# A value slot's second half fetched in two quarters, with query and key weights laid out in quarters

## The edit

The query and key weights are stored on the host in four quarters of 256 output columns instead of two halves of 512, so that a quarter of the slot holds the weights of two heads. The matmuls read their weights there; the number, shapes and order of the matmuls stay. The second half of V3 is no longer one transfer of 2 MB behind the fourth quarter of the projection. It is two transfers of 1 MB, one behind the third quarter and one behind the fourth. Both count on the same semaphore, so all later waits on that semaphore ask for 16 more.

```diff
+QUARTERF = SLOTF // 4
+AFTER_Q = NSLOT + PREFIX.index("q")
...
+        def quarter(k, n):
+            return ring[:, (4 * (k % NSLOT) + n) * QUARTERF:(4 * (k % NSLOT) + n + 1) * QUARTERF].rearrange("p (k n) -> p k n", k=KC)
...
         def half_ready(eng, k, h):
-            eng.wait_ge(ld_half[2 * (k % NSLOT) + h], 16 * (k // NSLOT + 1))
+            eng.wait_ge(ld_half[2 * (k % NSLOT) + h], 16 * (k // NSLOT + 1 + (h == 1 and k % NSLOT == AFTER_Q % NSLOT and k >= AFTER_Q)))
...
                 for h in range(2):
+                    if k == AFTER_Q and h == 1:
+                        for n in (2, 3):
+                            sp.wait_ge(pe["qkv"], n + 1)
+                            sp.dma_start(quarter(k, n), wv_w[int(kind[1:]), :, n * QUARTERF:(n + 1) * QUARTERF]
+                                         .rearrange("p (k n) -> p k n", k=KC)).then_inc(ld_half[2 * (k % NSLOT) + h], 16)
+                        continue
                     if k >= NSLOT:
                         sp.wait_ge(*released(k - NSLOT, h))
...
                         ins = te.matmul(bank[:, 4 + n % 2, (h % 2) * TOK:(h % 2 + 1) * TOK],
-                                        half[2 * (k % NSLOT) + h // 4][:, c, h % 4 * DH:(h % 4 + 1) * DH], fl[:, c, :],
+                                        quarter(k, h // 2)[:, c, h % 2 * DH:(h % 2 + 1) * DH], fl[:, c, :],
                                         start=(c == 0), stop=(c == KC - 1))
...
-    d["wqk_p"] = L0["Wqk_p"].reshape(P, KC, 2, 2, PD // 2).transpose(2, 0, 3, 1, 4).reshape(2, P, SLOTF)
+    d["wqk_p"] = L0["Wqk_p"].reshape(P, KC, 2, 4, PD // 4).transpose(2, 0, 3, 1, 4).reshape(2, P, SLOTF)
```

## What the kernel has to compute

```python
fl = _ln(xf, pn_g, pn_b)                    # 256 tokens of 1024
q, k = split(fl @ Wqk_p, 2, -1)             # Wqk_p 1024 x 2048, 8 heads of 128
pw = softmax(q k^T * dph ** -0.5)
pf = merge(pw @ heads(fl @ Wv_p) + dwconv(...)) @ Wout_p
ww = attn(ln(pooled), Wqk_w)                # window attention, 2 x 4 MB of weights
wv = heads(_ln(xw, wn_g, wn_b) @ Wv_w)      # Wv_w 16384 x 1024, 16 slots of 4 MB
out = merge(nds @ wv + dwconv(wv)) @ Wout_w + ... + x   # Wout_w 1024 x 16384, 16 slots
# then conv, relu, conv, + x (twice), and ten steps of the flow
```

## Baseline

| | before |
|---|---|
| Time, median of 3 | 716.74 us |
| Profiled execution, own time | 716.67 us |
| Its span in the profile | 714.9 us |
| TensorE matmul busy | 643.1 us, 90% |
| SyncE's queue q1 | 198.53 MB, 72.8% of 16 engines' span |
| Chain of waits | PE 69%, DMA 25%, DVE 4% |
| Granted TensorE clock, mean | 0.963 |

### One profiled run, no edit

The page is one execution under the profiler, slowest core; times in us unless marked ns, Lnnn a source line. Parts: engine busy times, 40 slices in busy tenths (PEclk is TensorE's granted clock), DMA queues, the critical chain, the costliest instruction groups (busy, mean ns, idle before and its releaser), DMA issues.

```text
span 714.9 us, 22856 instructions
## 1 busy us (share of the span) xinstructions
PE 643.1 (90%) x10128; PEld 402.9 (56%) x10128; DVE 408.9 (57%) x635; ACT 328.2 (46%) x622; POOL 237.3 (33%) x250
## 2 busy tenths in 40 slices
PE   5998899998995657877898799999999999999996
PEld 3784585465452224544456466666666666666662
DVE  5730000069043512123244439999999999999996
ACT  1310000151000001102121249999999999999994
POOL 1000000010001400000000037878787877777773
PEclk9999799999998778999999999999999999999999
DMA  9999999999999999999997563444444444444431
GB/s 372 424 402 407 429 426 426 425 428 426 427 427 422 427 428 427 425 428 425 427 427 297 143 165 97 122 120 121 120 120 126 115 121 120 128 113 128 113 98 61
DMA packets 33963, 201.66 MB, mean 282 GB/s; under 512 B 5504, under 2 KB 6928, under 8 KB 23632
## 3 DMA queue, kind: packets, MB, share of 16 engines
q1 hardware_dynamic: 33088, 198.53, 72.8%
q10 hardware_dynamic: 672, 1.41, 0.5%
q0 software_dynamic: 112, 0.32, 0.1%
HBM read 164.98 MB, written 1.84 MB: 233 GB/s over the span
## 4 chain that ended last, share of the span: by engine, by line
PE 69%; DMA 25%; DVE 4%; issue 1%; ACT 1%; SPq 0%; DVEq 0%; ACTq 0%
PE bank L592 29%; DMA ring<-wout_w 15%; PE bank L600 11%; PE bank L402 8%; PE bank L418 7%; PE bank L526 4%; PE bank L471 4%; DMA ring<-wqk_p 3%; DMA ring<-wout_p 3%; DMA ring<-wv_w 3%; PE bank L552 3%; DMA xw<-x_window 1%; PE bank L557 1%; DVE reg_g L709 1%; PE bank L445 1%
## 5 line engine op out<-in xcount | busy, mean ns | idle before, releaser
L592 PE MATMUL bank<-ring 32*32 32x480 f32 x4800 | 283.5, 568 | 1.3 <-DMA ring<-reg_a 1.3
L600 PE MATMUL bank<-ring 32*32 32x480 f32 x1600 | 186.2, 564 | 1.2 <-ACT ring L1082 0.8
L592 PEld LDWEIGHTS bank<-ring 32*32 32x32 f32 x4800 | 125.3, 103 | 39.4 <-issue 25.7
L1144 POOL TENSOR_TENSOR ring<-ring 128x480 f32<-128x480 f32 x40 | 48.8, 1221 | 175.1 <-DVE ring L930 175.1
L418 PE MATMUL bank<-ring,small 128*32 128x256 f32 x1152 | 79.5, 424 | 30.3 <-DMA ring<-wout_w 24.6
L600 PEld LDWEIGHTS bank<-ring 32*32 32x32 f32 x1600 | 77.8, 104 | 37.0 <-issue 11.4
L418 PE MATMUL bank<-ring,xw 128*32 128x256 f32 x1024 | 62.8, 405 | 12.9 <-DMA ring<-wv_w 12.9
L418 PEld LDWEIGHTS bank<-ring,small 128*32 128x32 f32 x1152 | 39.6, 119 | 60.9 <-issue 22.3
L1155 POOL TENSOR_TENSOR ring<-ring 128x480 f32<-128x480 f32 x40 | 48.6, 1215 | 56.9 <-DVE ring L957 56.9
L765 DVE SCALAR_TENSOR_TENSOR reg_a<-bank,prm 128x512 f32<-128x512 f32 x4 | 2.8, 691 | 101.4 <-PE bank L478 101.4
L402 PE MATMUL bank<-reg_a,ring 128*128 128x256 f32 x256 | 57.9, 388 | 2.8 <-DMA ring<-wqk_p 2.0
(11 more groups left out here) (190 smaller groups left out, 981.6 us busy)
## 6 DMA issues: line engine op xcount, KB each, us to landing
ring<-wv_w SPq DMA_DIRECT2D x32, 2048.0 KB, 28.5
ring<-wout_w SPq DMA_DIRECT2D x30, 2048.0 KB, 36.5
ring<-reg_a SPq DMA_DIRECT2D x60, 204.0 KB, 2.6
ring<-wqk_p SPq DMA_DIRECT2D x4, 2048.0 KB, 18.7
ring<-wqk_w SPq DMA_DIRECT2D x4, 2048.0 KB, 19.0
ring<-reg_a SPq DMA_DIRECT2D x60, 136.0 KB, 2.5
ring<-wv_p SPq DMA_DIRECT2D x2, 2048.0 KB, 18.9
ring<-wout_p SPq DMA_DIRECT2D x2, 2048.0 KB, 22.1
```

The costliest lines, as they stand in the source:

```text
L592: last = te.matmul(bank[QUAD * j:QUAD * (j + 1), field, 0:NF], mat(m, (j + t) % NCH), whole[at_, 2 + off:S + off, :], start=(n == 0), stop ...
L600: last = te.matmul(bank[at_, to, 0:NF], mat(m, j), from_[at_, :], start=start, stop=stop, skip_group_check=True)
L1144: p.tensor_tensor(cxy[q], f01[q][:, 0:NF], f01[q][:, NF:2 * NF], ALU.mult).then_inc(po["cxy"], 1)
```

## A guess before measuring

The prediction took the weight stream to bound the kernel where the change acts; filling its dry stretch gives back 1.7 us, so 716.7 - 1.7 = 715.0 us, between 714.4 and 716.5 us.

## Measured

Run time stayed within half a per cent, down by 0.22%.

| | before | after |
|---|---|---|
| Time, median of 9 and 9 | 716.8 us (716.24 to 717.53) | 714.98 us (714.45 to 717.68) |
| Ratio, 95% interval | | 0.9978 (0.9967 to 0.9988) |
| Profiled execution: own time, span | 716.67, 714.9 us | 714.94, 713.1 us |
| TensorE matmul busy | 643.1 us | 641.5 us |
| SyncE's queue q1 | 198.53 MB in 33088 packets | 198.53 MB in 33232 packets |

The account below looks back on a forecast made before the run.

Parts of the forecast that it names:

- The hole: Weight stream just after 52 us: DMA engines run dry, V3's second half being issued only at about 52.6 us; 1.5 to 2.0 us.
- idle engine time: Lower bound on the time regained just after 52 us: idle DMA shares 0.92 + 0.09 + 0.37 + 0.09 = 1.5 us.
- missing bytes: Upper bound on the time regained just after 52 us: 4 us less (33 + 213 + 229 + 377)/426 = 2.0 us.
- the middle: Gain taken as 1.7 us, between 1.5 and 2.0, as some bytes are small image packets costing their time anywhere.
- That it reaches the end: After the key weights, TensorE's work and later slot releases move with the stream; no second hole; TensorE-bound loop only starts earlier.
- The ways to a slower kernel: Half-size transfers run less well, a gap opens beside the image's transfer, TensorE's clock drops: 717.7 us; chance of slower 0.07.
- the partial gain: Just after 52 us the first microsecond stays dry, so only part returns: about 715.8 us; no chance of its own given.

## Review

### Why the prediction was right

**What bounds the kernel.** The prediction held that the 16 DMA engines, streaming weights at 426 GB/s, set the pace where the change acts. Shown: a useless transfer of 1 MB in this stream made the kernel 3.5 us slower by medians (ratio 1.0038, 1.0025 to 1.0052, which is 2.7 us), though no arithmetic waits for its data. From the key projection at 79 us to 158 us the chain of waits runs over TensorE, with the DMA engines full beside it (share 1.01); there the delay of the key weights is passed on by TensorE's later start. The Trainium skill, "DMA: Bandwidth & Descriptors", section "Where 436 GB/s comes from", puts the ceiling of the 16 ports at 435 GB/s; the trace agrees with a stream just under it, 426. The same section has loads from HBM bound at about 358 GB/s; on this one core the measured 426 stands above that.

**The hole and its cause.** The main cause of the 1.8 us is that the second half of value slot V3 was issued only after the whole query projection, at 52.60 us, just as the DMA engines ran out of work. With both transfers kept and the quarter layout too, but both issued late, the kernel took 716.73 us beside 716.69 before, ratio 0.9999 (0.999 to 1.0008), and the key transfer took 20.70 us as before: the early issue alone gives the gain. One megabyte issued 7 us earlier keeps the engines working. The Trainium skill, "Perfetto Trace Analysis", section "DMA Optimizations", says that splitting transfers may let some of them start sooner, and that this may shorten a task whose DMA engines are generally idle. Here they are idle in one place only, and there the runs agree: the split without the earlier start gave nothing measurable, and with it 1.8 us.

**What the hole consists of.** The prediction did not say, and the packets of the kernel before show it. The engines finish their last packets between 52.3 and 52.7 us (one goes on alone), so they stand empty hardly at all before the issue itself. The first packet of the half issued at 52.60 us starts at 53.56, 0.96 us later, and the first 16 packets take 0.6 to 1.5 us each, where a packet of the same 16 KB takes 0.61 us in the full stream. With both transfers late, and with 0.5 MB early and 1.5 MB late, the same lag is 0.95 and 0.96 us. So the hole is almost wholly the start of a transfer into an empty queue. The early megabyte gives the engines work while the next transfer starts.

**The size.** Two bounds were given, 1.5 us by idle engine time and 2.0 us by missing bytes, and 1.7 between them. The key transfer became 1.79 us shorter (20.70 to 18.91) and the kernel 1.8 us faster by medians. The hole set this and not the megabyte, which is 2.5 us of transfer: with 0.5 MB early, the key transfer became 1.22 us shorter, just the 1.23 us that 0.5 MB takes. The reason given for the middle was wrong. It held that some of the bytes in the hole were small packets of the image. But all 14 packets that start from 53 to 54 us are SyncE's, 13 of them 16 KB of weights, and the image, issued at 52.62 us by ScalarE, has its first packet at 57.26. The right reason is in the slow first packets. With the bytes spread over their packets, the five microseconds from 52 us moved 269 GB/s before and 421 after, which is 5 x 152/426 = 1.8 us; the idle engine time in them is 1.3 us, as engines count as busy in packets that are slow. So the idle time was the poorer bound, and that 1.7 fell within 0.1 us of the measured gain is in part luck. The Trainium skill, "DMA: Bandwidth & Descriptors", section "Issuing engines are not separate DMA queues", says that transfers issued from different engines run on the same 16 DMA engines and interleave. The trace agrees: the image's load landed in 24.9 us (26.7 before), ten times the 2.5 us that 1 MB takes at 426 GB/s.

**That it reaches the end.** The key projection starts 1.82 us earlier (76.87 for 78.69 us), the last transfer ahead of the loop 1.87 us (411.01 for 412.88), and the span is 1.8 us shorter; nothing was given back on the way.

**The ways to a slower kernel.** It was feared that two transfers of half the size run less well, and that TensorE would get a lower clock. Neither came: no gap lies between the two (DMA share 1.02, 1.09 and 1.00 from 53 to 56 us), and the mean granted clock is 0.971 for 0.963. The clock did not make the gain either: the 128 matmuls of the key projection take 29.58 us in both kernels. Nor did the partial gain, where the first microsecond stays dry: that microsecond now moves 422 to 426 GB/s, where before it moved 375 and then 44.

### What to carry to other kernels

Where a stream of transfers sets the pace, look for the one stretch in which its share falls below 1, and for the release that the next transfer waited for. It is not enough that the next transfer is issued when the queue runs dry: here its first bytes moved 0.96 us later, and slowly. A release in finer steps helps if the consumer frees the buffer in the same order, which here took a new layout of the weights. In these runs the gain was the smaller of the hole (1.79 us) and of what was issued into it (1.22 us for 0.5 MB). Single microseconds of the DMA share are to be read with care, as a packet counts where it starts. A transfer that nobody needs, put once through the hole and once beside it, shows that the stream is the bound and roughly how deep the hole is (1.48 us by the filler).

### What the hardware did that was not expected

TensorE's granted clock falls in different places in executions of about the same work. In the profiled execution of the kernel before, the key projection ran at 0.88 over its first 14 us (at 0.50, the lower level of 1.2 GHz, from 78 to 82 us, then at the full 2.4 GHz) and took 29.58 us, and the output projection ran at 1.00 in 27.70 us. With both transfers late, a kernel of the same median time, the key projection ran at 1.00 and the output projection at 0.94 in 29.40 us. Each fall came after waits for weights in which TensorE rested, but much the same rests were not always followed by one: ahead of the key projection TensorE rested 0.85, 3.74 and 2.00 us in the first and 1.50, 3.73 and 1.65 us in the second.

That second execution took 718.47 us, 1.7 us over its median. The output projection lost just as much, but it is not the reason: TensorE next waits for a value slot, which lands at 228.04 us in the kernel before and at 228.40 in the other, a difference that the first loads already had (0.4 us). What counts is the clock at 350 us, where the chain leaves the weights and stays with the arithmetic up to the loop. TensorE's matmuls on output weights there, in the kernel before and then with both transfers late:

```profile
347.15 1.93 PE L418 MATMUL bank<-ring,small 128*32 128x256 f32 x32 [1.54 <-DMA ring<-wout_w]
```

```profile
347.46 3.20 PE L430 MATMUL bank<-ring,small 128*32 128x256 f32 x32 [3.04 <-DMA ring<-wout_w]
```

The second had rested longer before it (3.04 us) and ran at 0.50 from 348 to 350 us. Its flow's loop starts 1.39 us later (417.08 for 415.69), with 0.4 us of that from the first loads, so the clock is left with about 1 us; another 0.4 us lies inside the loop and was not followed. So here a lower clock cost nothing where the next step waited for weights anyway, and about 1 us where it did not. This widens the spread of single executions to about the size of the effect studied here, and only medians of many executions, or the length of one transfer from a fixed point, tell such effects apart.
